# Edge counts of a graph network: the cells' one-hots laid with the gathered row innermost

## The chip, the core and the metric

The kernel runs on one core of a Trainium2 chip. The metric is the device time of one execution in microseconds. A core has a matrix engine (TensorE; its matmuls are PE in the profile and its weight loads PEld), a vector engine (VectorE, DVE), a scalar engine (ScalarE, ACT), a general engine (GpSimd, POOL) and a sync engine that issues transfers (SyncE, SP). The engines run their own instruction streams side by side and wait for one another on semaphores.

A matmul has two operands. The stationary one is loaded into the array by a weight load (LDWEIGHTS), and the moving one is streamed through it column by column, here 125 columns for a product. The results go to PSUM, the accumulator memory. Both operands are read from SBUF, the on-chip memory.

## The reference

Eight layers follow each other on 3125 nodes of 256 features, each as `x = x + layer(layernorm(x))`: graph layers (attention over 53125 edges, two convolutions that sum weighted neighbours, and three attention convolutions) and mixture-of-experts layers in turn. Several graph layers need the same graph: for every pair of nodes (destination, source), how many edges lead from the one to the other, and the sum of the weights of these edges. In the reference these are segment sums:

```
agg = segment_sum(edge_weight[:, None] * h[src], dst, n)     # convolutions: a matrix of weight sums times h
out = segment_sum(h[src] * w[:, None], dst, n)               # attention: the counts say how often a pair occurs
```

The edges come sorted by destination. The kernel computes the two 3125 x 3125 matrices once, in the stage `count_edges`, and stores them as `edge_counts` (16-bit integers) and `edge_sums` (f32).

## The kernel before

The stage `count_edges` (lines 725 to 957) makes the two matrices out of one-hot products. The constants are `SUB = 5`, `PER = 4`, `BLK = SUB * PER = 20`, `TB = 5`, `GD = 100`, `P = 125`, `T = 25`, `PARTS_OF = 3`, `WE = 128`.

A *window* is five destination nodes. For each of the 625 windows a run of 128 consecutive edges that covers its edges has been gathered as one row, and the rows are turned so that the 128 edges of a window lie on the 128 partitions. For each edge there are three numbers: `lo`, the source node modulo 125; `key`, a number from 0 to 124 that combines the source's tile of 125 (25 of them) with the destination within the window (5), and lies out of that range where the edge does not belong to the window; and the weight, which `part` holds as three bf16 parts.

A *block* is four windows (four gathered rows, `PER`), so 20 destinations. There are 157 blocks. For each block:

- VectorE (function `one`, lines 825 to 834) makes three tiles by comparing against a ramp. `low` (L829) has, for each edge, a one at its `lo` among 128 places; it is laid as 128 x 4, the four rows innermost. `cell` (L830) has a one at its `key` among 125 places; it is laid as 4 x 125, the places innermost. `heavy` (L833) is `low` times each of the three weight parts, laid as 3 x 128 x 4.
- TensorE (function `products`, lines 859 to 877) multiplies, for each row `s` of the four, `low` of that row (stationary, every fourth element) by `cell` of that row (moving, 125 elements next to each other) into the counts (L868, four matmuls), and the three parts of `heavy` by the same `cell` into the weight sums (L875, twelve matmuls). In the first 625 destinations further small matmuls (L871) add the self loops to the counts.
- ScalarE (function `keeps`, L917) copies both results out of PSUM into `turned` and `sums`.

Five blocks make a *group* of 100 destinations, and there are 32 groups. Behind the products of the first block of the next group TensorE turns the counts of a finished group by 25 transposes (function `turns`, L884), ScalarE writes them as 16-bit integers (function `lays`, seven activations, L925), and SyncE stores sums (L945) and counts (L947).

The order on each engine is the order of the program, and the waits are these. VectorE may begin `low` of block b when the products of block b - 2 are done (both sets of tiles are two deep). TensorE may begin block b when ScalarE has kept block b - 2, and `low` and `cell` of b are ready; its twelve L875 matmuls then wait for `heavy`. ScalarE keeps block b when its products are done and when it has finished `lays` of the group before. The transposes of a group begin when its last block is kept.

Of the kernel before, what the change touches and what calls it, by code (L numbers as in the profile page):

```python
# [19 lines left out]
BF16 = mybir.dt.bfloat16  # L20
# [3 lines left out]
ALU = mybir.AluOpType  # L24
# [7 lines left out]
T = N // P  # L32
# [11 lines left out]
SUB = 5  # L44
PER = BLK // SUB
WINDOWS = N // SUB
WP = WINDOWS // P
WE = 128
# [676 lines left out]
def count_edges(nc, g, counts, weights, rows_of):  # L725

    with Phase(nc) as ph:
# [10 lines left out]
        lane = ph.sb("lane", [WE, 128], BF16)  # L738
        lanes = ph.sb("lanes", [WE, 128, PER], BF16)
        lo = ph.sb("lo", [WE, BLOCKS * PER], BF16)  # L740
        key = ph.sb("key", [WE, BLOCKS * PER], BF16)
# [2 lines left out]
        ident16 = ph.sb("ident16", [P, P], BF16)  # L744
        low = ph.sb("low", [WE, 2, 128, PER], BF16)
        heavy = ph.sb("heavy", [WE, 2, PARTS_OF, 128, PER], BF16)
        cell = ph.sb("cell", [WE, 2, PER, SUB * T], BF16)
        turned = ph.sb("turned", [P, T, GD])
        sums = ph.sb("sums", [ROWS, 2, T, GD])
        total = ph.sb("total", [GD, N], U16)  # L750
# [9 lines left out]
        cell_ready = ph.sem("cell_ready")  # L760
# [13 lines left out]
        def field(k):  # L774
            return got[:, :, k * WE:(k + 1) * WE]
# [13 lines left out]
        @block.vector  # L789
        def _(dve):  # L790
            then = Steps(dve, setup)
            dve.memset(sums[:], 0.0).then_inc(cleared, 1)
            dve.memset(turned[:], 0.0).then_inc(cleared, 1)
            then(dve.tensor_copy(ident16[:], g.ident[0:P, 0:P]))
            dve.wait_ge(made, 2)
            then(dve.tensor_copy(lane[:], lane_i[:]))
            then(dve.tensor_copy(lanes[:], lane[:].unsqueeze(2).to_broadcast([WE, 128, PER])))
            then(dve.tensor_copy(base[:], base_i[:]))
            then(dve.memset(lo[:], 0.0))
            then(dve.memset(key[:], -1.0))  # L800
            then(dve.memset(value[:], 0.0))
            dve.wait_ge(landed, 16 * WP)
            then(dve.tensor_copy(srcf[:], field(1)))
            then(dve.tensor_scalar(hi[:], srcf[:], 4195.0, None, ALU.mult))
            then(dve.tensor_copy(hi_i[:], hi[:]))
            then(dve.tensor_scalar(hi_i[:], hi_i[:], 19, None, ALU.arith_shift_right))
            then(dve.tensor_copy(hi[:], hi_i[:]))
            then(dve.scalar_tensor_tensor(out=srcf[:], in0=hi[:], scalar=-float(P), in1=srcf[:], op0=ALU.mult, op1=ALU.add))
            then(dve.tensor_copy(dstf[:], field(0)))
            then(dve.tensor_tensor(dstf[:], dstf[:], base[:].unsqueeze(2).to_broadcast([P, WP, WE]), ALU.subtract))  # L810
            then(dve.tensor_scalar(dstf[:], dstf[:], -1.0, float(SUB), ALU.max, ALU.min))
            then(dve.tensor_scalar(outside[:], dstf[:], float(SUB), None, ALU.is_equal))
            then(dve.scalar_tensor_tensor(out=outside[:], in0=dstf[:], scalar=0.0, in1=outside[:], op0=ALU.is_lt, op1=ALU.add))
            then(dve.scalar_tensor_tensor(out=dstf[:], in0=hi[:], scalar=float(SUB), in1=dstf[:], op0=ALU.mult, op1=ALU.add))
            then(dve.scalar_tensor_tensor(out=dstf[:], in0=outside[:], scalar=1024.0, in1=dstf[:], op0=ALU.mult, op1=ALU.add))
            dve.sem_inc(fields_ready, 1)
            dve.sem_inc(block_used, 2)
            dve.sem_inc(block_kept, 2)
            dve.sem_inc(flip_kept, 4)
            dve.wait_ge(fields_kept, 6)  # L820
            for n in range(PARTS_OF):
                then(dve.tensor_copy(part[:, n], value[:]))
                if n < PARTS_OF - 1:
                    then(dve.tensor_tensor(value[:], value[:], part[:, n], ALU.subtract))

            def one(b, i, m):
                at = bass.ds(b * PER, PER)
                dve.wait_ge(block_used, b + 1)
                dve.tensor_tensor(low[:, m], lanes[:], lo[:, at].unsqueeze(1).to_broadcast([WE, 128, PER]), ALU.is_equal).then_inc(low_ready, 1)  # L829
                dve.tensor_tensor(cell[:, m], lane[:, 0:SUB * T].unsqueeze(1).to_broadcast([WE, PER, SUB * T]),  # L830
                                  key[:, at].unsqueeze(2).to_broadcast([WE, PER, SUB * T]), ALU.is_equal).then_inc(cell_ready, 1)
                dve.wait_ge(low_ready, b + 1)
                dve.tensor_tensor(heavy[:, m], low[:, m].unsqueeze(1).to_broadcast([WE, PARTS_OF, 128, PER]),  # L833
                                  part[:, :, at].unsqueeze(2).to_broadcast([WE, PARTS_OF, 128, PER]), ALU.mult).then_inc(heavy_ready, 1)

            with dve.Fori(0, BLOCKS // 2) as i:
                for m in range(2):
                    one(i * 2 + m, i, m)
            for b in range(BLOCKS // 2 * 2, BLOCKS):
                one(b, b // 2, b % 2)  # L840

        @block.tensor
        def _(pe):
            pe.wait_ge(fields_ready, 1)
            for k, x in enumerate((srcf, dstf, None)):
                for m in range(WP):
                    in_ = got[:, m, 2 * WE:3 * WE].bitcast(F32) if x is None else x[:, m]
                    out = acc[:, k // 2, k % 2] if m < 4 else flip[:, k]
                    last = pe.transpose(out[:, m % 4 * P:(m % 4 + 1) * P], in_, g.ident[0:P, 0:P])
            last.then_inc(fields_turned, 1)  # L850
            pe.wait_ge(fields_kept, 6)

            def own_of(first):
                for t in sorted({first // P, (first + SUB - 1) // P}):
                    lo, hi = max(first, t * P), min(first + SUB, t * P + P, LOOPED)
                    if lo < hi:
                        yield t, lo, hi

            def products(b, m, block_of=None):
                at = acc[:, m]  # L860
                pe.wait_ge(block_kept, b + 1)
                pe.wait_ge(low_ready, b + 1)
                pe.wait_ge(cell_ready, b + 1)
                for s in range(PER):
                    part_of = at[:, 0, s * SUB * T:(s + 1) * SUB * T]
                    first = 0 if block_of is None else block_of * BLK + s * SUB
                    own = [] if block_of is None else list(own_of(first))
                    pe.matmul(part_of, low[:, m, :, s], cell[:, m, s], start=True, stop=not own)  # L868
                    for k, (t, lo, hi) in enumerate(own):
                        into = part_of[0:P, t * SUB + lo - first:t * SUB + hi - first]  # L870
                        pe.matmul(into, ident16[:], ident16[:, lo - t * P:hi - t * P], start=False, stop=k == len(own) - 1)  # L871
                pe.wait_ge(heavy_ready, b + 1)
                for s in range(PER):
                    for n in range(PARTS_OF):
                        last = pe.matmul(at[:, 1, s * SUB * T:(s + 1) * SUB * T], heavy[:, m, n, :, s], cell[:, m, s],  # L875
                                         start=n == 0, stop=n == PARTS_OF - 1)
                last.then_inc(block_used, 1)

            def turns(j, kept):
                pe.wait_ge(block_kept, kept + 2)  # L880
                for f, (a, e) in enumerate(FLIPS):
                    pe.wait_ge(flip_kept, j * len(FLIPS) + f + 1)
                    for h in range(a, e):
                        last = pe.transpose(flip[0:GD, f % 4, (h - a) * P:(h - a + 1) * P], turned[:, h], g.ident[0:P, 0:P])  # L884
                    last.then_inc(flip_ready, 1)

            def group(j, odd, blocks=TB, looped=False, before=True):
                for s in range(blocks):
                    products(j * TB + s, (odd * TB + s) % 2, j * TB + s if looped else None)
                    if s == 0 and before:  # L890
                        turns(j - 1, j * TB)

            for j in range(STATIC):
                group(j, j % 2, looped=True, before=j > 0)
            with pe.Fori(0, (GROUPS - 1 - STATIC) // 2) as i:
                for odd in range(2):
                    group(i * 2 + (STATIC + odd), 1 - odd)
            group(GROUPS - 1, (GROUPS - 1) % 2, LAST)
            turns(GROUPS - 1, BLOCKS)
# [2045 lines left out]
```

## Time and profile before

| What | Value |
|---|---|
| median of three runs | 5513.65 us |
| the three runs | 5480.74, 5513.65 and 5514.64 us |
| the profiled execution's own time | 5482.84 us |
| its span | 5481.2 us |
| busy in the span: PE, PEld, DVE, ACT, POOL | 4182.2, 3672.4, 2419.2, 1982.1, 815.3 us |
| the stage that makes the counts | from 1004 to about 1345 us of the span |

The stage is some 6% of the span. A row of a timeline gives start, duration, engine, line, operation, the tiles, the shapes and the number of merged instructions; in brackets stands how long the engine had been idle and what ended that wait. The duration of a row with x12 runs from the start of the first to the end of the last of the twelve.

### The profile page before, as it was taken

The numbers are of one execution on the slowest core, as the hardware profiler recorded it, in microseconds if no ns is written. First come the engines' busy times: TensorE is split into PE (matmuls) and PEld (weight loads), VectorE is DVE, ScalarE is ACT, GpSimd is POOL, SyncE is SP. The second block draws the span as 40 slices with busy tenths as digits, with TensorE's granted clock in tenths as the row PEclk, the third lists the DMA queues.
The fourth block names the chain that finished last, engine by engine and source line by source line (L and its number), as shares of the span: only waits on it lengthen the run. The fifth ranks groups of instructions, "written<-read, shape, count | busy, mean of one in ns | idle before, by whom it ended". The sixth has DMA issues, their size and how long they took to land. (4 is left out here: it accounts for less than half of the span.)

```text
span 5481.2 us, 81192 instructions
## 1 busy us (share of the span) xinstructions
PE 4182.2 (76%) x24539; PEld 3672.4 (67%) x24540; DVE 2419.2 (44%) x4231; ACT 1982.1 (36%) x3279; POOL 815.3 (15%) x798
## 2 busy tenths in 40 slices
PE   2467767576474996695899899899399959789576
PEld 2355656575354983385788788688299859789454
DVE  4334435887433003213797697697511140110323
ACT  1323221586231014242565566565244310210322
POOL 1555554000250000121000000000022200000000
PEclk9677778898697997797999999899599979999788
DMA  4333331344234311132110111111222133233000
GB/s 144 99 90 85 92 89 53 116 181 160 60 99 133 153 75 32 44 116 70 49 58 35 51 57 39 47 58 39 60 71 83 51 128 149 78 133 149 19 18 25
DMA packets 171637, 450.49 MB, mean 82 GB/s; under 512 B 26533, under 2 KB 110989, under 8 KB 155150
## 3 DMA queue, kind: packets, MB, share of 16 engines
q1 hardware_dynamic: 135502, 351.88, 18.1%
q0 software_dynamic: 36032, 97.42, 6.3%
q8 instruction: 42, 0.69, 0.1%
q14 instruction: 61, 0.50, 0.0%
HBM read 352.96 MB, written 106.48 MB: 84 GB/s over the span
## 5 line engine op out<-in xcount | busy, mean ns | idle before, releaser
L2493 PE MATMUL p_acc<-p_H,p_eT 125*125 125x256 f32 x3750 | 824.0, 379 | 0.0
L2493 PEld LDWEIGHTS p_acc<-p_H,p_eT 125*125 125x125 f32 x3750 | 695.8, 187 | 106.1
L1122 POOL DMA_INDIRECT p_message<-edge_table,p_index x425 | 461.2, 1085 | 332.7 <-PE p_acc L1335 204.1
L1335 PE MATMUL p_acc<-p_message,p_spread 125*125 125x260 f32 x1666 | 424.9, 421 | 30.3 <-issue 28.9
L2040 DVE TENSOR_REDUCE p_mean<-F 128x1 f32<-128x3125 f32 x10 | 34.0, 3403 | 930.4 <-PEq L89 930.4
L1794 ACT ACTIVATE p_hid<-p_up,p_b1s 128x125 f32<-128x125 f32 x764 | 270.8, 365 | 417.1 <-PE p_up L1770 362.1
L1770 PEld LDWEIGHTS p_up<-p_xT,p_w1s 128*128 128x128 f32 x3056 | 377.3, 199 | 55.6 <-issue 42.4
L1335 PEld LDWEIGHTS p_acc<-p_message,p_spread 125*125 125x125 f32 x1666 | 347.1, 210 | 100.2 <-issue 33.1
L1770 PE MATMUL p_up<-p_xT,p_w1s 128*128 128x125 f32 x3056 | 386.0, 284 | 34.6 <-issue 17.2
L1778 PE MATMUL p_down<-p_w2s,p_hid 128*125 128x256 f32 x1528 | 363.7, 386 | 24.0 <-ACT p_hid L1794 20.4
L1778 PEld LDWEIGHTS p_down<-p_w2s,p_hid 128*125 128x125 f32 x1528 | 277.2, 190 | 73.3 <-ACT p_hid L1794 30.3
L2416 ACT ACTIVATE p_eT<-p_turned 125x500 f32<-125x500 f32 (+1 forms) x525 | 251.2, 539 | 204.5 <-PE p_turned L2486 186.9
L716 ACT ACTIVATE AT<-p_acc 128x200 f32 x96 | 32.4, 337 | 788.2 <-PE p_acc L705 788.2
L502 PE MATMUL p_turned<-identity,p_slot 125*128 125x125 f32 x400 | 88.8, 375 | 283.7 <-DVE p_slot L470 280.3
L1387 POOL IOTA p_order_i<- 125x200 int32 x3 | 1.1, 382 | 1971.1 <-SPq L87 1971.1
L705 PE MATMUL p_acc<-sums_first,H 125*128 125x200 f32 x1600 | 273.5, 333 | 5.4 <-PEq L698 5.4
L705 PEld LDWEIGHTS p_acc<-sums_first,H 125*128 125x128 f32 x1600 | 270.9, 190 | 6.2 <-PEq L695 6.2
L705 PE MATMUL p_acc<-p_second,H 125*128 125x200 f32 x1600 | 273.3, 332 | 0.0
L705 PEld LDWEIGHTS p_acc<-p_second,H 125*128 125x128 f32 x1600 | 271.0, 190 | 0.0
L502 PEld LDWEIGHTS p_turned<-identity,p_slot 125*128 125x128 f32 x400 | 59.6, 188 | 312.8 <-DVE p_slot L470 310.0
L2346 DVE CUSTOM_DVE_ANT_0 p_e_room<-p_S,p_pen 125x3125 f32<-125x3125 f32 x75 | 256.2, 3416 | 19.6 <-DVE p_pen L2340 15.6
L2356 DVE SCALAR_TENSOR_TENSOR p_e_room<-p_e_room,p_H,p_e_low 125x3125 f32<-125x3125 f32 x75 | 260.0, 3467 | 9.7 <-ACT p_e_low L2402 8.7
(480 smaller groups left out, 6956.7 us busy)
## 6 DMA issues: line engine op xcount, KB each, us to landing
sums_first<-edge_sums SPq DMA_DIRECT2D x48, 1250.0 KB
p_second<-edge_sums SPq DMA_DIRECT2D x48, 1250.0 KB, 6.8
p_count<-edge_counts SPq DMA_DIRECT2D x75, 762.9 KB
edge_sums<-p_sums SPq DMA_DIRECT2D x32, 1250.0 KB, 4.5
edge_counts<-p_total SPq DMA_DIRECT2D x32, 610.4 KB
p_w1s<-in_L_ffn_W SPq DMA_DIRECT2D x16, 1024.0 KB
p_got<-made SPq DMA_DIRECT2D x25, 560.0 KB
p_dst_all<-dst_row SPq DMA_DIRECT2D x25, 531.2 KB
```

What stands on the lines that cost most here:

```text
L502: last = pe.transpose(turned[:, k, h * P:(h + 1) * P], slot[:, k, h * 128:(h + 1) * 128], g.ident[0:P, 0:P])
L705: last = pe.matmul(acc[:, m, h, 0:2 * GD], M[:, t, h * 128:(h + 1) * 128], heavy[m][0:P, :, t], start=(t == 0), stop=(t == T - 1))
L1122: pool.indirect_dma_start(message[:, m, k, :], None, table, bass.IndirectOffsetOnAxis(ap=index[:, m, k:k + 1], axis=0)).then_inc(landed[m] ...
L1335: last = pe.matmul(at, spread[:, k], message[0:P, m, k], start=(k == 0), stop=(k == R_CH - 1))
L1770: last = pe.matmul(up[:, c % 4, 0:UN], w1s[:, s, h, c * 128:(c + 1) * 128], xT[:, h], start=(h == 0), stop=(h == KH - 1))
L1778: last = pe.matmul(down[:, 0:C], hid[:, c], w2s[:, s, c], start=(c == 0), stop=(c == HC - 1))
L1794: act.activation(hid[:, c], up[:, c % 4, 0:UN], ACT.Gelu, bias=b1s[:, s, c:c + 1]).then_inc(hid_ready, 1)
L2040: then(dve.tensor_reduce(mean[:, h:h + 1], F[:, h], AX_X, ALU.add))
L2346: dve.tensor_tensor_reduce(out=e[:, s], in0=S[:], in1=pen[:], scale=1.0, scalar=0.0, op0=ALU.add, op1=ALU.max, accum_out=peak[:, s:s + 1]) ...
L2356: dve.scalar_tensor_tensor(out=e[:, k % 2], in0=e[:, k % 2], scalar=d_of(t), in1=e_low[:], op0=ALU.add, op1=ALU.max).then_inc(leaky_ready, 1)
L2416: act.activation(eT[:, r % 4, 0:n], turned[:, r % 4, 0:n * P].rearrange("p (a n) -> p a n", a=n), ACT.Copy).then_inc(run_kept, 1)
L2493: last = pe.matmul(acc[:, s, 0:C], eT[:, r % 4, a % 4], H[:, a, 0:C], start=(a == 0), stop=(a == T - 1))
```

## The change

The tile `cell` is laid as 125 x 4 in place of 4 x 125: for each of the 125 places the four rows lie innermost, as in `low`. VectorE compares `lanes` (the ramp, each number four times over) with the four keys of the block, in place of `lane` (the ramp once) with one key broadcast over 125 places. The products take row `s` out of the new tile, so the moving operand of L868 and L875 is read with a step of four elements, which is 8 bytes, in place of one element, 2 bytes. The number of instructions and their order are the same on every engine.

```
-        cell = ph.sb("cell", [WE, 2, PER, SUB * T], BF16)
+        cell = ph.sb("cell", [WE, 2, SUB * T, PER], BF16)
...
-                dve.tensor_tensor(cell[:, m], lane[:, 0:SUB * T].unsqueeze(1).to_broadcast([WE, PER, SUB * T]),
-                                  key[:, at].unsqueeze(2).to_broadcast([WE, PER, SUB * T]), ALU.is_equal).then_inc(cell_ready, 1)
+                dve.tensor_tensor(cell[:, m], lanes[:, 0:SUB * T],
+                                  key[:, at].unsqueeze(1).to_broadcast([WE, SUB * T, PER]), ALU.is_equal).then_inc(cell_ready, 1)
...
-                    pe.matmul(part_of, low[:, m, :, s], cell[:, m, s], start=True, stop=not own)
+                    pe.matmul(part_of, low[:, m, :, s], cell[:, m, :, s], start=True, stop=not own)
...
-                        last = pe.matmul(at[:, 1, s * SUB * T:(s + 1) * SUB * T], heavy[:, m, n, :, s], cell[:, m, s],
+                        last = pe.matmul(at[:, 1, s * SUB * T:(s + 1) * SUB * T], heavy[:, m, n, :, s], cell[:, m, :, s],
                                          start=n == 0, stop=n == PARTS_OF - 1)
```

## Rows read from the trace of the kernel before

**Rows 1.** Stretches, first and whole stage: length; PE, PEld, DVE, ACT, POOL busy; clock; DMA.

```profile
1000.00:1010.00 10.00, 4.29 (x49) 4.24 (x50) 8.64 (x15) 2.34 (x5) 0.00 (x0) 0.50 0.01 2
...
1004.00:1336.00 332.00, 261.95 (x3412) 238.25 (x3412) 287.20 (x472) 264.44 (x527) 0.00 (x0) 0.99 0.47 176
```

**Rows 2.** Groups of the stage: line, engine, tiles, shapes, count | busy us, mean ns | idle.

```profile
L833 DVE TENSOR_TENSOR p_heavy<-p_low,p_part 128x1536 bf16<-128x1536 bf16 x157 | 149.7, 953 | 0.0
...
L830 DVE TENSOR_TENSOR p_cell<-p_lane,p_key 128x500 bf16<-128x500 bf16 x157 | 105.9, 675 | 0.0
...
L829 DVE TENSOR_TENSOR p_low<-p_lanes,p_lo 128x512 bf16<-128x512 bf16 x157 | 66.3, 423 | 42.3 <-PE p_acc L875 41.9 <-DVE p_part L822 0.3
```

**Rows 3.** Timeline of one group, from its transposes to the next ones.

```profile
1164.03 2.83 PE L884 MATMUL p_flip<-identity,p_turned 125*100 125x125 f32 x25
...
1164.66 3.14 ACT L925 ACTIVATE p_total<-p_flip 100x500 uint16<-100x500 f32 x7 [1.08 <-PE p_flip L884]
...
1167.63 0.69 ACT L917 ACTIVATE p_turned<-p_acc 125x500 f32<-125x500 f32 x1
...
1168.00 0.31 SPq L947 DMA_DIRECT2D edge_counts<-p_total  x1
1168.13 0.69 ACT L917 ACTIVATE p_sums<-p_acc 125x500 f32<-125x500 f32 x1
...
1168.87 0.42 PE L868 MATMUL p_acc<-p_cell,p_low 128*128 128x125 bf16 x4 [1.11 <-ACT p_sums L917]
...
1169.13 0.84 PE L875 MATMUL p_acc<-p_cell,p_heavy 128*128 128x125 bf16 x12
...
1170.12 0.42 DVE L829 TENSOR_TENSOR p_low<-p_lanes,p_lo 128x512 bf16<-128x512 bf16 x1 [0.32 <-PE p_acc L875]
...
1170.46 0.67 DVE L830 TENSOR_TENSOR p_cell<-p_lane,p_key 128x500 bf16<-128x500 bf16 x1
...
1171.05 0.95 DVE L833 TENSOR_TENSOR p_heavy<-p_low,p_part 128x1536 bf16<-128x1536 bf16 x1
...
1171.92 0.42 DVE L829 TENSOR_TENSOR p_low<-p_lanes,p_lo 128x512 bf16<-128x512 bf16 x1
...
1172.25 0.67 DVE L830 TENSOR_TENSOR p_cell<-p_lane,p_key 128x500 bf16<-128x500 bf16 x1
...
1172.84 0.95 DVE L833 TENSOR_TENSOR p_heavy<-p_low,p_part 128x1536 bf16<-128x1536 bf16 x1
...
1173.48 0.63 ACT L917 ACTIVATE p_sums<-p_acc 125x500 f32<-125x500 f32 x1
...
1173.85 0.87 PE L875 MATMUL p_acc<-p_cell,p_heavy 128*128 128x125 bf16 x12 [0.39 <-DVE p_heavy L833]
...
1174.56 2.83 PE L884 MATMUL p_flip<-identity,p_turned 125*100 125x125 f32 x25
...
1175.18 3.14 ACT L925 ACTIVATE p_total<-p_flip 100x500 uint16<-100x500 f32 x7 [1.07 <-PE p_flip L884]
```

**Rows 4.** One line's instructions: count, duration ns min/median/max, first and last start.

```profile
L884 PE MATMUL p_flip<-identity,p_turned x800: 267/270/446, 1016.1 to 1344.2; 125*100 125x125 f32 x160
L875 PEld LDWEIGHTS p_acc<-p_cell,p_heavy x1884: 110/113/152, 1006.4 to 1335.9; 128*128 128x128 bf16 x189
L875 PE MATMUL p_acc<-p_cell,p_heavy x1884: 216/218/313, 1006.4 to 1335.9; 128*128 128x125 bf16 x189
L1508 PEld LDWEIGHTS p_inverse<-p_value,p_one_row x125: 102/133/152, 1445.0 to 3948.8; 125*128 125x128 bf16 x125
```

**Rows 5.** Timeline of the stage's first microseconds and of its end.

```profile
1008.20 1.42 PE L875 MATMUL p_acc<-p_cell,p_heavy 128*128 128x125 bf16 x12
...
1336.27 0.32 SPq L947 DMA_DIRECT2D edge_counts<-p_total  x1
...
1341.86 3.33 ACT L925 ACTIVATE p_total<-p_flip 100x500 uint16<-100x500 f32 x7 [3.60 <-DMA edge_counts<-p_total]
```

## The prediction

> **What bounds the kernel now.** Only one stage is touched, so I read that stage alone. First the busy time by stretch: from 1004 to 1336 us VectorE is busy 287 of 332 us, ScalarE 264 and TensorE 262 [rows 1]. No engine has the stage to itself; VectorE leads by little. So a faster VectorE cannot give back all that it saves, and the stage has to be followed group by group.
>
> The timeline of one group [rows 3] shows the chain. The reader should start at the transposes at 1164.03 and follow who waits for whom. ScalarE writes the turned counts (1164.66, 3.14 us), and only then keeps the next block (1167.63 and 1168.13). TensorE has waited 1.11 us for that keep and starts the block's products at 1168.87. VectorE waits for these products to free the tiles, and starts `low` at 1170.12. From there it runs two blocks without a gap: `low` 1170.12, `cell` 1170.46, `heavy` 1171.05, `low` 1171.92, `cell` 1172.25, `heavy` 1172.84 to 1173.79. TensorE waits 0.39 us for the last `heavy`, runs its twelve matmuls at 1173.85, and begins the next transposes at 1174.56. The period is 1174.56 - 1164.03 = 10.53 us, in five pieces: 4.84 up to the products at 1168.87, 1.25 until `low`, 3.67 on VectorE, 0.06 to the matmuls, 0.71 for them. The 800 transposes, 25 to a group, say that there are 32 groups [rows 4], so 31 such periods or their equivalents lie between the ends.
>
> **The change part by part.** *The vector instruction.* There are 157 `cell` instructions of 675 ns [rows 2]. `low` compares 512 bf16 elements in 423 ns and `heavy` multiplies 1536 in 953 ns: (953 - 423) / 1024 = 0.518 ns an element. Both of these read the four rows innermost. The old `cell`, 500 elements in 675 ns, is the only one of the three whose second operand stands still along the innermost dimension. The new one has `low`'s shape of access: the same ramp, the keys broadcast over the middle, four elements innermost. I take `low`'s rate: 423 - 12 x 0.518 = 417 ns, so 258 ns less. The bounds are 675 (nothing gained) and 417.
>
> All 157 of them together are 157 x 0.258 = 40.5 us. What lies on the path is less. In a group only two of the five `cell` instructions stand on the chain above, those at 1170.46 and 1172.25; the other three are followed by VectorE's own waits for TensorE (0.32 us at 1170.12, and 42.3 us in the whole stage before `low` [rows 2, 3]) and only lengthen these. So a period loses 2 x 0.258 = 0.52 us and becomes 10.01.
>
> What is late next? The transposes also need the last keep of the group. Its second copy ends at 1173.48 + 0.63 = 1174.11, against a start at 1174.56 [rows 3]. The block it keeps is one of the two on the chain, so the keep comes 0.26 us earlier, at 1173.85, and the transposes at 1174.04: 0.19 us is left, about three times the 0.05 us between the keep that ends at 1168.82 and the products at 1168.87. The store of the counts is no bound either. At the end of the stage ScalarE waited for one such store: issued at 1336.27, it let ScalarE go on at 1341.86, 5.59 us later [rows 5]. In the steady part a store is issued at 1168.00 and `lays` goes on at 1175.18, 7.18 us later [rows 3]; 0.52 less leaves 1.07 us to spare.
>
> The sum is 31 x 0.52 = 16.1 us. The blocks before the first transposes are counted as one of the 31; much of them falls into the stretch at the lower clock [rows 1], where TensorE is slow and VectorE's gain is worth less.
>
> *The moving operand.* Sixteen matmuls a block read 125 columns with a step of 8 bytes in place of 2. No matmul in the rows before reads its moving operand so, and this is the disputed cost. Let c be the time from one matmul to the next. Now it is (0.87 - 0.22) / 11 = 0.059 us [rows 3, 4]. On the chain stand 28 matmuls (sixteen at 1168.87, twelve at 1173.85), so the period is 10.01 + 28 x (c - 0.059). If TensorE becomes the bound, the period is 4.84 + 64 c, the four blocks behind 1168.87 one after the other. The longer of the two counts; they cross at c = 0.098.
>
> The bounds from rows: below, nothing, c = 0.059, since a step cannot make the stream faster than its 125 columns go now. Above, twice that. The price of a half pace can be seen where the clock granted was half, 0.50 of full speed, which is 1.2 in place of 2.4 GHz [rows 1]: twelve of the same matmuls took 1.42 us there [rows 5], (1.42 - 0.31) / 11 = 0.101 us. The transposes, also 125 columns but of f32, go at (2.83 - 0.27) / 24 = 0.107 us [rows 3, 4]. I take 0.107 for the upper end. Between them lies the nearest row to what happens: the weight loads of these very products already read with a step of 8 bytes. They take at least 110 ns, where a load of 128 columns with a step of one element takes at least 102 [rows 4], and they keep up with the matmuls. That is 8 ns for 128 columns.
>
> By this I take c unchanged, because TensorE already reads 128 columns of this step within each matmul's time and is not held by it. But a weight load and the moving stream need not be read alike, so I keep 0.107 as the other end.
>
> The Trainium skill speaks to this on both sides (SBUF — State Buffer, "Door 1: The DMA port swizzle"): SBUF has lines of 16 bytes, two accesses to a line are enough for full rate, and each crossing into a new line costs something. A step of 8 bytes gives just two per line, so by the first half the sum stays at -16.1, and by the second half taken strictly every other column would pay, which is the half-pace rival below; no row of this trace shows a moving operand with a step.
>
> *The rest.* ScalarE's copies, the PSUM layout, the transfers and the instruction count are unchanged and cost nothing; they are not hidden, they are the same.
>
> **The sum.** 5482.84 - 16.1 = 5467 us against the profiled execution. The three runs are 5480.74, 5513.65 and 5514.64 us, so that execution stands with the lowest, 31 us under the median; the same saving from the median would be 5498.
>
> **The rivals.**
>
> *Half pace of the moving read (slower).* If the stepped stream gives one column where two came, c = 0.107, and a period is 4.84 + 64 x 0.107 = 11.69 us, 1.16 more than now: 31 x 1.16 = 36 us, 5519. It decides from c = 0.059 + 0.52 / 28 = 0.078 on, where the gain is eaten. For it: no moving operand of that kind in the trace, and the weight loads spread a few ns. Against it: these loads are as strided and fit into 59 ns. 13 in 100. A still worse read, twice 0.107, would make 4.84 + 64 x 0.214 = 18.5 us a period and some 250 us more, about 5730: 4 in 100.
>
> *A small toll.* If the moving stream pays what the weight loads show, 8 ns, or up to the 19 ns of the break-even, the period is 0.30 us shorter than now to unchanged: 5473 to 5483. 14 in 100.
>
> *All of VectorE's saving lands.* If the pipeline settles so that VectorE alone paces all five blocks, the saving is the full 40.5 us: 5442. For it: 287 of 332 us busy. Against it: the 1.11 us wait of TensorE for ScalarE's keep is a fixed point in each period, and VectorE waits behind it. 4 in 100.
>
> *The vector instruction stays at its pace.* If `cell` does not reach `low`'s rate, nothing moves: 5483. The shape of access is `low`'s, so 3 in 100.
>
> **How the numbers follow.** The forecast, c unchanged and 0.52 us a period, has 62 in 100: 5467 us. Its own range is 5455 (a third `cell` of the five comes onto the path, 8 us more, and some run-up) to 5498 (the same saving from the higher of the levels of the three runs). With the toll and the half pace at 5519 the range is 5450 to 5525; outside stay the full saving, the worse read, and the half pace started from the higher level: about 1 in 6. A measurement of this kernel tells from no change about 1%, 55 us. The forecast, the toll, the idle change and the half pace all lie within that; even the full saving is 0.7%. Faster by over 1% has 3 in 100, for the full saving together with a spread between runs like the one above; slower by over 1% has 7, the worse read and part of the half pace; within 1% has 90.
>
> **What would show it.** In the profile after: `cell` at 417 ns, `low` and `heavy` as they are. Twelve L875 matmuls in 0.87 us at the full clock, and weight loads as now; 1.4 us or so for the twelve would be the half pace. Transposes 10.0 us apart, with VectorE's waits before `low` longer by about 157 x 0.258 - 16 = 24 us than the 42.3 now, and TensorE's 0.39 us waits for `heavy` still there on the second of the two blocks. If the transposes are 10.5 us apart with a fast `cell`, the matmuls took the gain; if they are under 9.8, the chain I drew was wrong.

## The result, and the profile after

The changed kernel is slower, by 1%. Eleven runs have a median of 5545.66 us (5522.69 to 5575.73) against 5495.45 us for the kernel before (5466.28 to 5514.64), a ratio of 1.0098 with a 95% interval from 1.0071 to 1.0125. That is 50 us more, where 16 us less was forecast; the time lies above the range of 5450 to 5525 us, and just short of the 55 us where "slower by over 1%" begins.

The profiled execution took 5559.97 us, with a span of 5558.3 us. Its stage first. The window over the stage's middle, to be read like the second line of [rows 1] (length; busy time of PE, PEld, DVE, ACT, POOL; granted clock; DMA):

```profile
1100.00:1200.00 100.00, 98.63 (x867) 95.99 (x866) 65.86 (x123) 71.32 (x139) 0.00 (x0) 1.00 0.41 155
```

TensorE is now busy 98.6 of 100 us at the full clock, and VectorE only 66. The bound has changed hands. The instructions of the tile of the cells, with count and duration in ns (min/median/max), and what the next `low` waited for (us, times):

```profile
L875 PE MATMUL p_acc<-p_cell,p_heavy x1884: 271/296/302, 1033.4 to 1419.9; 128*128 128x125 bf16 x189
L830 DVE TENSOR_TENSOR p_cell<-p_lanes,p_key x157: 409/412/419, 1032.0 to 1414.2; 128x500 bf16<-128x500 bf16 x157
```

```profile
  PE p_acc L875: 128.9, 154
```

VectorE got what was forecast, 412 ns in place of 675 [rows 2]. It lost all of it, and more, in waiting: 128.9 us before `low` where there were 41.9. One period on TensorE, to be read beside [rows 3]:

```profile
1157.31 2.85 PE L884 MATMUL p_flip<-identity,p_turned 125*100 125x125 f32 x25
1159.99 0.64 PE L868 MATMUL p_acc<-p_cell,p_low 128*128 128x125 bf16 x4
1160.45 1.57 PE L875 MATMUL p_acc<-p_cell,p_heavy 128*128 128x125 bf16 x12
1162.18 0.63 PE L868 MATMUL p_acc<-p_cell,p_low 128*128 128x125 bf16 x4 [0.15 <-ACT p_sums L917]
1162.63 1.57 PE L875 MATMUL p_acc<-p_cell,p_heavy 128*128 128x125 bf16 x12
1164.02 0.65 PE L868 MATMUL p_acc<-p_cell,p_low 128*128 128x125 bf16 x4
...
1168.21 1.58 PE L875 MATMUL p_acc<-p_cell,p_heavy 128*128 128x125 bf16 x12
1169.61 2.85 PE L884 MATMUL p_flip<-identity,p_turned 125*100 125x125 f32 x25
```

Twelve matmuls take 1.57 us in place of 0.87, so one follows the other in (1.57 - 0.30) / 11 = 0.116 us, where it was 0.059. The period is 1169.61 - 1157.31 = 12.30 us, where it was 10.53. The waits of TensorE for `heavy` are gone, and only 0.15 us of the 1.11 us wait for ScalarE's keep is left. The transposes themselves are as before, 2.85 us. From first to last over the whole stage:

```profile
L884 PE MATMUL p_flip<-identity,p_turned x800: 267/270/415, 1044.6 to 1427.2; 125*100 125x125 f32 x160
```

They spread over 382.6 us in place of 328.1 [rows 4], 54.5 us more. The twenty-five periods without self loops explain 25 x 1.77 = 44 us. The other ten came in the first five periods, which carry the self-loop matmuls as well and went from 10.64 to 12.71 us; behind these thirty periods only one block is left. The profiled execution as a whole is 77 us longer than that of before; besides the 54.5 us, the first transposes began 28.5 us later, of which 27.3 us lie ahead of all changed code: the first `low` began at 1031.7 us in place of 1004.4. The start of the transposes fell between 994 and 1045 us in the profiles of all kernels below, in no order that follows the edits; the first run below, which has the kernel before up to its last layer, has it at 1030.7 in place of 1016.1. This difference belongs to the spread from run to run, and not to the change.

### The profile page after: what moved, and what is told of

Its sections match the earlier page's. It is cut to its first block and busy times, and to the rows that moved or that the text cites. A ratio compares the mean times of both kernels' runs of the same rounds, so it can differ in the third digit from the quotient of the medians.

```text
span 5558.3 us, 81192 instructions
## 1 busy us (share of the span) xinstructions
PE 4294.4 (77%) x24539; PEld 3802.4 (68%) x24540; DVE 2386.2 (43%) x4231; ACT 1989.3 (36%) x3279; POOL 813.6 (15%) x798
```

## The experiments

The theory after the result: the moving operand's step costs TensorE's stream, whatever else runs. Three forms of it and a rival were to be told apart. "Bytes": the stream keeps its rate as long as the step is short enough in bytes. "Pairs": it takes two neighbouring bf16 at a time, so that any step halves it. "Lines": it pays where two columns do not share a 16-byte line; this form is not among the expectations of the first run, but the steps of 6 and 8 bytes there bear on it. The rival "contention": the step costs only because VectorE or the stepped weight loads read at the same time.

### The step by itself

A phase behind the last layer, in which only TensorE works. Each kind of operand has its own line:

```
+            for _ in range(64):
+                pe.matmul(out[:, 0:125], still(1), moving(4), start=True, stop=True)
...
```

> The kernel before, with a phase behind its last layer in which TensorE alone runs 256 matmuls of 125 bf16 columns and then 64 for each kind of operand: the moving operand with a step of 1, 2, 3, 4, 5 and 8 elements; the stationary operand with a step of 2 and 4 (moving 1); both with a step of 4; and an f32 moving operand with a step of 1, 2 and 4. VectorE does nothing then. Theory 'bytes' (the stream keeps its rate as long as two columns lie within a certain number of bytes): steps 1 and 2 (2 and 4 bytes) about 55 to 59 ns a matmul, step 4 (8 bytes) about 116, step 8 (16 bytes) 116 or more. Theory 'pairs' (the stream takes two neighbouring bf16 at a time, so any step costs): step 1 about 57, every other step about 116. Theory 'contention' (the step costs only because VectorE or the stepped weight loads read at the same time): step 4 with unstepped weights about 57, and 116 at most for both operands with step 4. With the stationary operand alone stepped all expect about 57.

The lines' matmuls (count; ns; first and last start). The first six rows have a moving bf16 operand with a step of 1, 2, 3, 4, 5 and 8 elements; then come the stationary operand alone with a step of 4, both with a step of 4, and an f32 moving operand with a step of 1, 2 and 4. The 64 f32 products of each kind leave 128 records, two for each, and all f32 figures are for one record:

```profile
L2850 PE MATMUL p_out<-p_mv,p_st x64: 218/218/218, 5502.9 to 5506.4; 128*128 128x125 bf16 x64
L2852 PE MATMUL p_out<-p_mv,p_st x64: 217/218/220, 5506.4 to 5510.0; 128*128 128x125 bf16 x64
L2854 PE MATMUL p_out<-p_mv,p_st x64: 245/249/251, 5510.1 to 5515.4; 128*128 128x125 bf16 x64
L2856 PE MATMUL p_out<-p_mv,p_st x64: 277/293/294, 5515.4 to 5522.6; 128*128 128x125 bf16 x64
L2858 PE MATMUL p_out<-p_mv,p_st x64: 318/318/319, 5522.7 to 5531.6; 128*128 128x125 bf16 x64
L2860 PE MATMUL p_out<-p_mv,p_st x64: 402/402/403, 5531.7 to 5545.8; 128*128 128x125 bf16 x64
L2864 PE MATMUL p_out<-p_mv,p_st x64: 218/218/218, 5551.3 to 5554.7; 128*128 128x125 bf16 x64
L2866 PE MATMUL p_out<-p_mv,p_st x64: 279/296/299, 5554.8 to 5562.1; 128*128 128x125 bf16 x64
L2868 PE MATMUL p_out<-p_mf,p_sf x128: 272/275/288, 5562.2 to 5576.4; 128*128 128x125 f32 x128
L2870 PE MATMUL p_out<-p_mf,p_sf x128: 272/272/278, 5576.5 to 5590.7; 128*128 128x125 f32 x128
L2872 PE MATMUL p_out<-p_mf,p_sf x128: 382/402/403, 5590.8 to 5619.2; 128*128 128x125 f32 x128
```

The time from first to last start, divided by 63 (127 for f32), is the time a matmul (for f32, a record) takes in the stream:

| Step of the moving operand | ns a matmul | bytes of a matmul's 125 steps, per ns |
|---|---|---|
| bf16, 1 (2 bytes) | 56 | 4.5 |
| bf16, 2 (4 bytes) | 57 | 8.8 |
| bf16, 3 (6 bytes) | 84 | 8.9 |
| bf16, 4 (8 bytes) | 114 | 8.8 |
| bf16, 5 (10 bytes) | 141 | 8.9 |
| bf16, 8 (16 bytes) | 224 | 8.9 |
| f32, 1 (4 bytes) | 112 | 4.5 |
| f32, 2 (8 bytes) | 112 | 8.9 |
| f32, 4 (16 bytes) | 224 | 8.9 |

So, at steps up to 16 bytes, the stream covers at most about 8.9 bytes of a partition in a nanosecond, the skipped bytes included. Up to a step of 4 bytes a bf16 operand does not feel that, and from there on the time is in proportion to the step. "Pairs" falls with the step of 2, "contention" with the step of 4 at 114 ns while VectorE did nothing and the weights had no step. "Lines" falls too: a step of 6 bytes already costs half as much again, though two and more of its columns share 16 bytes, and 8 bytes, with two to a line, cost double. One reading by lines stays open: a price of 224 / 125 = 1.8 ns for each 16-byte line that the stream enters, shared by the columns in it, gives the same times as the 8.9 bytes from a step of 4 bytes on, and only a step over 16 bytes, which no run has, would tell the two apart. A stepped stationary operand alone costs nothing (L2864, 54 ns), and beside a stepped moving operand next to nothing (L2866, 116). A stationary step of 2 (L2862) took 83 ns, but it was measured right behind the step of 8, over a stretch with the granted clock at 0.63, and so it tells nothing of the step.

### The rows in pairs

```
-        cell = ph.sb("cell", [WE, 2, SUB * T, PER], BF16)
+        cell = ph.sb("cell", [WE, 2, PER // 2, SUB * T, 2], BF16)
...
-                    pe.matmul(part_of, low[:, m, :, s], cell[:, m, :, s], start=True, stop=not own)
+                    pe.matmul(part_of, low[:, m, :, s], cell[:, m, s // 2, :, s % 2], start=True, stop=not own)
...
```

> The change with the four rows in two pairs: the tile of the cells is 2 x 125 x 2, so that VectorE still compares two neighbouring elements with two keys, and the products read with a step of two elements, 4 bytes. Theory 'bytes': the vector instruction about 417 ns, matmuls at about 58 ns, the period of a group 10.0 us, the time about 16 us (0.3%) under the kernel before, a ratio of 0.997. Theory 'pairs': matmuls at about 116 ns, a period of 12.3 us as in the changed kernel, about 50 us (1%) over the kernel before. Theory 'contention': in between.

The median of twelve runs is 5469.36 us against 5487.9 for the kernel before in the same series, a ratio of 0.9974 with an interval from 0.9957 to 0.9991. Durations, and one period from the transposes to the next:

```profile
L875 PE MATMUL p_acc<-p_cell,p_heavy x1884: 217/222/311, 1023.7 to 1340.4; 128*128 128x125 bf16 x189
L830 DVE TENSOR_TENSOR p_cell<-p_lanes,p_key x157: 409/414/421, 1022.3 to 1336.3; 128x500 bf16<-128x500 bf16 x157
```

```profile
1164.74 2.85 PE L884 MATMUL p_flip<-identity,p_turned 125*100 125x125 f32 x25
...
1174.13 0.91 PE L875 MATMUL p_acc<-p_cell,p_heavy 128*128 128x125 bf16 x12 [0.37 <-DVE p_heavy L833]
1174.89 0.29 PE L884 MATMUL p_flip<-identity,p_turned 125*100 125x125 f32 x1
```

VectorE keeps its fast instruction, two neighbours being enough for it, and TensorE keeps nearly its full stream: (0.91 - 0.22) / 11 = 0.063 us. The period is 10.15 us. So this version is a quarter of a per cent ahead of the kernel before, about what the prediction had forecast for the change itself, while the changed kernel was 1% behind it in a series of its own.

### VectorE's part alone

```
-                    pe.matmul(part_of, low[:, m, :, s], cell[:, m, :, s], start=True, stop=not own)
+                    pe.matmul(part_of, low[:, m, :, s], cell[:, m].rearrange("e k s -> e (k s)")[:, s * SUB * T:(s + 1) * SUB * T], start=True, stop=not own)
...
```

> VectorE's part of the change alone: it compares and lays the tile as in the changed kernel, but the products read 125 neighbouring elements of it as before. They take the wrong columns, so the counts and sums and all that is computed from them differ; only the stage that makes the counts is to be compared. The prediction's chain: the vector instruction 412 ns, matmuls 59 ns, a period of 10.01 us against 10.53 before. Rival 'all of VectorE's saving lands': about 9.2. Rival 'ScalarE and TensorE bound the period already': 10.5.

One period:

```profile
1165.43 2.84 PE L884 MATMUL p_flip<-identity,p_turned 125*100 125x125 f32 x25
...
1170.29 0.42 PE L868 MATMUL p_acc<-p_cell,p_low 128*128 128x125 bf16 x4 [1.11 <-ACT p_sums L917]
...
1174.74 0.88 PE L875 MATMUL p_acc<-p_cell,p_heavy 128*128 128x125 bf16 x12 [0.39 <-DVE p_heavy L833]
1175.45 0.27 PE L884 MATMUL p_flip<-identity,p_turned 125*100 125x125 f32 x1
```

```profile
L884 PE MATMUL p_flip<-identity,p_turned x800: 267/270/321, 1014.6 to 1326.6; 125*100 125x125 f32 x160
```

The period is 10.02 us where 10.01 was expected, and the transposes spread over 312.0 us where they had 328.1: 16.1 us less. Of these, the thirty periods gave 15.4 us. The other 0.7 us are the stage's last nine transposes, which took 2.11 us before, at a granted clock of 0.50, and 1.28 us here, at 0.94. The wait for ScalarE's keep stands as before, at 1.11 us and 4.86 us behind the transposes. So the chain of [rows 3] was drawn rightly, and two of the five vector instructions of a group lie on it.

### VectorE's gain taken away, twice

First the old comparison writing into the new layout:

```
-                dve.tensor_tensor(cell[:, m], lanes[:, 0:SUB * T],
-                                  key[:, at].unsqueeze(1).to_broadcast([WE, SUB * T, PER]), ALU.is_equal).then_inc(cell_ready, 1)
+                dve.tensor_tensor(cell[:, m].rearrange("e k s -> e s k"), lane[:, 0:SUB * T].unsqueeze(1).to_broadcast([WE, PER, SUB * T]),
+                                  key[:, at].unsqueeze(2).to_broadcast([WE, PER, SUB * T]), ALU.is_equal).then_inc(cell_ready, 1)
```

> The change with the old comparison: the tile lies as in the changed kernel and the products read it with a step of four, but VectorE compares as before (one key broadcast over 125 places, written with a step of four). All theories that put the loss on TensorE's stream: the vector instruction about 675 ns, matmuls 116 ns, a period of 12.3 us as in the changed kernel, because VectorE is not on the chain any more. If VectorE's faster instruction still earned something there, the period is longer, up to 12.8.

```profile
L830 DVE TENSOR_TENSOR p_cell<-p_lane,p_key x157: 1266/1302/1349, 1024.4 to 1447.2; 128x500 bf16<-128x500 bf16 x157
```

```profile
1202.70 3.10 PE L884 MATMUL p_flip<-identity,p_turned 125*100 125x125 f32 x25
...
1216.36 0.39 PE L884 MATMUL p_flip<-identity,p_turned 125*100 125x125 f32 x1
```

The period is 13.66 us, outside what either side expected, and the run decides nothing: the instruction took 1302 ns and not 675, since the stepped write has a price of its own. So the same question was asked again with a write without a step, the ramp being f32:

```
+        lanes32 = ph.sb("lanes32", [WE, 128, PER])
...
-                dve.tensor_tensor(cell[:, m], lanes[:, 0:SUB * T],
+                dve.tensor_tensor(cell[:, m], lanes32[:, 0:SUB * T],
...
```

> The changed kernel with VectorE's gain taken away and the tile written without a step: the ramp that it compares with is f32 in place of bf16 (one more copy ahead of the stage). The stream of TensorE reads with a step of four as in the changed kernel. Theory 'TensorE's stream is the whole bound now': the vector instruction about 675 ns and the period still 12.3 us. Theory 'the faster instruction still earns': a period of up to 12.3 + 2 x 0.26 = 12.8 us.

```profile
L832 DVE TENSOR_TENSOR p_cell<-p_lanes,p_key x157: 671/673/679, 1002.0 to 1384.5; 128x500 bf16<-128x500 f32 x157
```

```profile
1152.08 2.85 PE L886 MATMUL p_flip<-identity,p_turned 125*100 125x125 f32 x25
...
1164.37 0.82 PE L886 MATMUL p_flip<-identity,p_turned 125*100 125x125 f32 x6
```

```profile
L886 PE MATMUL p_flip<-identity,p_turned x800: 267/270/447, 1014.7 to 1397.6; 125*100 125x125 f32 x160
```

(L832 and L886 are L830 and L884 of the other kernels.) At 673 ns the period is 12.29 us, the same as with 412, and the transposes of the stage spread over 382.9 us against 382.6. In the changed kernel VectorE's gain is worth nothing.

### The step doubled

```
-        cell = ph.sb("cell", [WE, 2, SUB * T, PER], BF16)
+        cell = ph.sb("cell", [WE, 2, SUB * T, 2 * PER], BF16)
...
-                dve.tensor_tensor(cell[:, m], lanes[:, 0:SUB * T],
+                dve.tensor_tensor(cell[:, m, :, 0:PER], lanes[:, 0:SUB * T],
```

> The suspected cost doubled: the four rows lie in groups of eight elements, four of them unused, so the products read with a step of 16 bytes; the vector instruction writes four elements and skips four. With 223 ns a matmul, as measured for this step by itself, and TensorE's four blocks one after the other behind the wait for ScalarE, the period is 4.84 + 64 x 0.223 = 19.1 us, 6.8 more than with a step of four, and the stage about 210 us longer than in the changed kernel. If the step cost by 16-byte lines (every column a line of its own from here on), the rate alone could be the same; if the cost stopped growing at half pace, the period stays at 12.3. A vector instruction over about 430 ns would show that the gap in the written tile costs VectorE too.

```profile
L875 PE MATMUL p_acc<-p_cell,p_heavy x1884: 380/404/409, 973.0 to 1672.8; 128*128 128x125 bf16 x189
L830 DVE TENSOR_TENSOR p_cell<-p_lanes,p_key x157: 410/414/418, 971.5 to 1661.6; 128x500 bf16<-128x500 bf16 x157
```

```profile
1220.87 4.94 PE L884 MATMUL p_flip<-identity,p_turned 125*100 125x125 f32 x25
1225.65 1.06 PE L868 MATMUL p_acc<-p_cell,p_low 128*128 128x125 bf16 x4
1226.53 2.88 PE L875 MATMUL p_acc<-p_cell,p_heavy 128*128 128x125 bf16 x12
...
1240.92 2.88 PE L875 MATMUL p_acc<-p_cell,p_heavy 128*128 128x125 bf16 x12
1243.62 0.59 PE L884 MATMUL p_flip<-identity,p_turned 125*100 125x125 f32 x2
```

The matmuls follow each other in (2.88 - 0.40) / 11 = 0.225 us, the rate of the table, so in the kernel too the cost grows with the step. The period, 22.75 us here, is longer than the 19.1 expected. Two things were left out of that sum. The block ahead of the wait for ScalarE now also outlasts that wait, so all five blocks count and not four: 5 x 3.6 = 18.0 us. And the transposes take 4.78 us until the next matmul, in place of 2.7, with the granted clock down to 0.58:

```profile
1220.87:1243.62 22.75, 22.75 (x106) 14.76 (x105) 8.11 (x15) 9.27 (x17) 0.00 (x0) 0.58 0.21 80
```

The neighbouring periods go by turns: the next one is 21.67 us at a clock of 0.66, because its transposes take 3.67 us until the next matmul; the five blocks take 18.0 us in both. From the first L875 matmul to the last the stage takes 699.8 us against 386.5 in the changed kernel, 313 us more where about 210 was expected.

## Why the prediction was wrong

**The vector instruction: right.** 412 ns measured, 417 forecast from `low`'s rate.

**What of it lies on the chain: right.** With this part alone the stage's transposes spread over 16.1 us less, the sum of the prediction; the period was 10.02 us where 10.01 was expected, and neither ScalarE's keep nor the store of the counts stepped in. That the total fits to a tenth is partly luck. The sum counted the blocks ahead of the first transposes as its thirty-first period. These lie outside the spread (they went from 11.7 to 10.5 us), and the 0.7 us of the last nine transposes, which no part of the sum meant, took their place. The 0.19 us that the prediction left between keep and transposes is nearly four times its 0.05 us, not three; nothing hangs on it.

**The moving operand: wrong, and this is the step that failed.** The prediction took c unchanged at 0.059 us "because TensorE already reads 128 columns of this step within each matmul's time", which meant the weight loads. They were the nearest row but no measure of the moving stream. The stationary operand with a step of 4 left the matmuls at 54 ns, and the moving operand with the same step took 114. In the changed kernel c was 0.116 us, and so the period was 12.30 us in place of 10.01. The loads' additional 8 ns, which priced the rival "small toll", were no toll of the stream. What lets a weight load get by is not shown by any run here.
**The rule that was weighed.** Two columns to a 16-byte line did not keep the rate: the step of 8 bytes took 114 ns in place of 56. The Trainium skill (SBUF — State Buffer, "Door 1: The DMA port swizzle") has two accesses to a 16-byte line suffice for full rate, by which a step of 8 bytes would be free. For a moving operand the measurement differs, and it decides. The other half that the prediction weighed, a cost for each new line, is not refuted: 1.8 ns a line fits every step from 4 to 16 bytes, as said above.

**The rival "half pace": the mechanism that came, with its price too small.** Its formula holds at the measured rate: 4.84 + 64 x 0.116 = 12.26 us against 12.30. But it was priced at 0.107 us, taken from f32 transposes and from the low clock, which gives 11.69; the 0.6 us between make 18 us over 30 periods. The rival said 36 us, and 54.5 came. Its chance was set at 13 in 100, on the strength of the weight loads, and the range ended 20 us below the time. With 18 us more for the price, and from the 5495.45 us of the eleven runs in place of 5482.84, this rival would have said about 5549 us, against 5545.66 measured. The formula itself ends where the block ahead of ScalarE's wait becomes the longer, as the doubled step showed.

**The break-even of 0.078 us: in keeping with the runs.** At 0.063 the version in pairs gains, at 0.116 the change loses.

## What to carry to other kernels

A layout that serves the vector engine may be paid for by whoever reads the tile, as here by TensorE. Before a moving operand gets a step, multiply the step in bytes by the columns: at some 8.9 bytes a nanosecond a bf16 operand has room for a step of two elements and none for four. Two neighbouring elements were enough for the fast vector instruction here, so the smallest interleaving that serves the writer is the one to try first. And a row of the stationary operand does not price the moving one; a phase of a few hundred matmuls behind the last layer does so directly. The granted clock is then to be read beside each row.

## What the runs showed of the hardware

- At steps up to 16 bytes the moving stream covers about 8.9 bytes of a partition in a nanosecond, skipped bytes included. An f32 operand, 112 ns a record of 125 columns without a step, has a step of 2 free and pays double at 4.
- That limit does not follow TensorE's clock. While the step of 8 was measured by itself, the granted clock was 0.52 of full speed, close to the lower of its two levels, 1.2 in place of 2.4 GHz, and the matmuls stayed at 402 to 403 ns from the first to the last. TensorE was busy all of that stretch, and just ahead of it, with the step of 5, the clock was full:

```profile
5523.00:5531.00 8.00, 8.00 (x59) 6.56 (x58) 0.00 (x0) 0.00 (x0) 0.00 (x0) 1.00 0.01 2
5532.00:5546.00 14.00, 14.00 (x64) 7.87 (x63) 0.00 (x0) 0.00 (x0) 0.00 (x0) 0.52 0.00 0
```

  The f32 operand with the same step of 16 bytes (L2872) took the same 402 ns with the clock full all through:

```profile
5560.00:5622.00 62.00, 59.58 (x405) 57.21 (x403) 0.00 (x0) 0.00 (x0) 0.00 (x0) 1.00 0.00 1
```

  Why the clock fell beside the one and not beside the other, no run shows. The matmuls with the step lost nothing by it; the price fell on others: the transposes of the doubled step's kernel took 4.94 and 3.83 us by turns, in place of 2.83.
- A vector instruction with two sources that writes 500 bf16 with a step of 8 bytes took 1302 ns, against 675 without a step. Writing four neighbours and skipping four cost nothing, 414 ns.
